# Expert activations turned by a transposing DMA instead of TensorE, with the second product two tiles behind

## The edit

The gelu of a tile is no longer transposed by TensorE. ScalarE and VectorE form the two fp16 halves from the unturned gelu in SBUF, side by side in `g_parts` (128 x 1024 fp16, 256 KB), and one transposing DMA, issued by ScalarE, writes all eight 128 x 128 blocks turned into `gT`. The second product of tile t-2 instead of t-1 now runs in step t, and the last step runs three of them in a row. ScalarE issues the DMA of tile t after it has weighed the bias of tile t, which waits for the eviction of tile t-2. On VectorE the low half comes ahead of the eviction. The waits for b1 and b2 use two existing semaphores in place of two of their own.

```diff
-        gelu_hi = w("gelu_hi", [P, 2, 4, P], F16)
-        gelu_lo = w("gelu_lo", [P, 2, 4, P], F16)
+        g_parts = w("g_parts", [P, 2, 2, FF], F16)
+        gT = w("gT", [P, 2, 2 * FF // P, P], F16)
...
             def second_product(t, at):
 
-                pe.wait_ge(S["g_lo"], t + 1)
+                pe.wait_ge(S[f"gT_in{t % 2}"], 16 * (t // 2 + 1))
                 if t > 0:
                     pe.wait_ge(S["y_evac"], t)
                 for k in range(4):
-                    gh, gl = gelu_hi[:, t % 2, k, :], gelu_lo[:, t % 2, k, :]
+                    gh, gl = gT[:, t % 2, k, :], gT[:, t % 2, 4 + k, :]
...
-            def turn_gelu(t):
-
-                pe.wait_ge(S["g_gelu"], t + 1)
-                if t > 0:
-                    pe.wait_ge(S["g_lo"], t)
-                for k in range(4):
-                    m = pe.matmul(ps[:, 5, k * P:(k + 1) * P], g32[:, t % 2, k * P:(k + 1) * P], ident[:],
-                                  start=True, stop=True, is_transpose=True)
-                m.then_inc(S["g_T"], 1)
...
-                if t == 1:
-                    turn_gelu(0)
-                if t > 0:
-                    second_product(t - 1, at[t - 1])
-                    turn_gelu(t)
-            second_product(MOE_TILES - 1, at[-1])
+                if t > 1:
+                    second_product(t - 2, at[t - 2])
+            for t in (MOE_TILES - 2, MOE_TILES - 1):
+                second_product(t, at[t])
...
+            def turn_gelu(t):
+
+                act.wait_ge(S["g_lo"], t + 1)
+                if t > 1:
+                    act.wait_ge(S["y_ready"], t - 1)
+                act.dma_start_transpose(out=gT[:, t % 2], in_=g_parts[:, t % 2].rearrange("p a d -> p (a d)"))\
+                    .then_inc(S[f"gT_in{t % 2}"], 16)
+
             def expert_tile(t):
                 if t + 1 < MOE_TILES:
                     turned(t + 1)
                 act.wait_ge(S["g_biased"], t + 1)
                 act.activation(g32[:, t % 2, :], g_in[:, t % 2, :], ACT.Gelu).then_inc(S["g_gelu"], 1)
+                if t > 1:
+                    act.wait_ge(S[f"gT_in{t % 2}"], 16 * (t // 2))
+                act.wait_ge(S["g_gelu"], t + 1)
+                act.activation(g_parts[:, t % 2, 0, :], g32[:, t % 2, :], ACT.Copy, scale=SX).then_inc(S["g_hi"], 1)
                 at = tile_value(act, tile_p, t)
                 if t > 1:
                     act.wait_ge(S["y_evac"], t - 1)
                 act.activation(b2_cw[:, t % 2, :], b2s[:, ds(at, 1), :].rearrange("p a d -> p (a d)"), ACT.Copy,
                                scale=cw_slot[:, t:t + 1]).then_inc(S["b2_weighed"], 1)
-                act.wait_ge(S["g_T"], t + 1)
-                act.activation(gelu_hi[:, t % 2].rearrange("p k n -> p (k n)"), ps[:, 5, :], ACT.Copy, scale=SX)\
-                    .then_inc(S["g_hi"], 1)
+                turn_gelu(t)
...
-                if t > 0:
-                    weighted(t - 1)
+                if t > 1:
+                    dve.wait_ge(S[f"gT_in{t % 2}"], 16 * (t // 2))
                 dve.wait_ge(S["g_hi"], t + 1)
-                dve.scalar_tensor_tensor(gelu_lo[:, t % 2].rearrange("p k n -> p (k n)"), ps[:, 5, :], SX,
-                                         gelu_hi[:, t % 2].rearrange("p k n -> p (k n)"), ALU.mult, ALU.subtract)\
-                    .then_inc(S["g_lo"], 1)
+                dve.scalar_tensor_tensor(g_parts[:, t % 2, 1, :], g32[:, t % 2, :], SX, g_parts[:, t % 2, 0, :],
+                                         ALU.mult, ALU.subtract).then_inc(S["g_lo"], 1)
+                if t > 1:
+                    weighted(t - 2)
 
             turned(0)
             dve.wait_ge(S["experts_made"], 1)
             for t in range(MOE_TILES):
                 expert_tile(t)
+            weighted(MOE_TILES - 2)
             weighted(MOE_TILES - 1)
```

More of the change, by code:

```diff
@@ L333, in program @@
             r_before experts_made r_1h nodes_ready nodes_made xg_in0 xg_in1 xg_in2 xg_in3 prep_hi prep_lo
-            ew_in eb1_in eb2_in w_made x_T xT_hi xT_lo g_ready g_biased g_gelu g_T g_hi g_lo y_ready y_evac yo_out0 yo_out1
+            ew_in w_made x_T xT_hi xT_lo g_ready g_biased g_gelu g_hi g_lo gT_in0 gT_in1 y_ready y_evac yo_out0 yo_out1
             x1_plus e_w e_x prep_step passed res_in0 res_in1 res_out0 res_out1 rows_out0
@@ L528, in expert_load @@
                              expert_w[8 * e:8 * e + 8].rearrange("b p d -> p b d")).then_inc(S["ew_in"], 16)
-                sp.dma_start(b1s[:, (e + 1) % SLOTS, :], b1[e].partition_broadcast(P)).then_inc(S["eb1_in"], 16)
+                sp.dma_start(b1s[:, (e + 1) % SLOTS, :], b1[e].partition_broadcast(P)).then_inc(S["block_io0"], 16)
             def expert_made(e):
-                sp.dma_start(b2s[:, (e + 1) % SLOTS, :], b2[e].partition_broadcast(P)).then_inc(S["eb2_in"], 16)
+                sp.dma_start(b2s[:, (e + 1) % SLOTS, :], b2[e].partition_broadcast(P)).then_inc(S["block_io1"], 16)
                 sp.wait_ge(S["ew_in"], 16 * (e + 1))
-                sp.wait_ge(S["eb1_in"], 16 * (e + 1))
-                sp.wait_ge(S["eb2_in"], 16 * (e + 1))
+                for k in range(2):
+                    sp.wait_ge(S[f"block_io{k}"], prep_full(PREPS + e + 1))
                 sp.sem_inc(S["w_made"], 1)
```

## The computation

```python
logits = flat @ router_w.T + router_b
topk_vals, topk_idx = jax.lax.top_k(logits, TOP_K)
topk_w = jax.nn.softmax(topk_vals, axis=-1)
out = jnp.zeros_like(flat)
for e in range(n_exp):
    cw = jnp.sum(jnp.where(topk_idx == e, topk_w, 0.0), axis=-1)
    y = jax.nn.gelu(flat @ w1[e].T + b1[e], approximate=False)
    y = y @ w2[e].T + b2[e]
    out = out + y * cw[:, None]
```

## Baseline

| what | value |
|---|---|
| time, median of 3 (lowest to highest) | 1768.4 us (1767.85 to 1770.37) |
| the profiled execution's own time | 1766.27 us |
| its span in the profile | 1764.8 us |
| TensorE matmul busy | 1681.1 us, 95% of the span |
| VectorE busy | 969.7 us, 55% |
| ScalarE busy | 538.5 us, 31% |
| GpSimd busy | 464.4 us, 26% |
| second product, its three matmul lines (L1251, L1252, L1253) | 216 each, 379 ns by the record |

### Its profile

The page is one execution under the profiler, slowest core; times in us unless marked ns, Lnnn a source line. Parts: engine busy times, 40 slices in busy tenths (PEclk is TensorE's granted clock), DMA queues, the critical chain, the costliest instruction groups (busy, mean ns, idle before and its releaser), DMA issues.

```text
span 1764.8 us, 26581 instructions
## 1 busy us (share of the span) xinstructions
PE 1681.1 (95%) x9268; PEld 869.1 (49%) x9268; DVE 969.7 (55%) x1910; ACT 538.5 (31%) x721; POOL 464.4 (26%) x424
## 2 busy tenths in 40 slices
PE   8999999999999999999999999999999899999970
PEld 4454444444455544455555554444445555555530
DVE  6666877866567743478784554434334433333326
ACT  4442332334346520133331234311111122222215
POOL 2211111148854457600000000013322122212213
PEclk9999999999999999999999999999999999999995
DMA  6210110144301024411123676745656587589336
GB/s 245 76 48 25 48 48 25 48 142 145 108 25 48 24 96 145 125 30 43 69 78 121 213 253 252 258 171 196 213 215 251 201 292 218 160 267 307 81 56 238
DMA packets 72353, 247.34 MB, mean 140 GB/s; under 512 B 11969, under 2 KB 12225, under 8 KB 72257
## 3 DMA queue, kind: packets, MB, share of 16 engines
q1 hardware_dynamic: 47920, 173.77, 27.7%
q0 software_dynamic: 24336, 72.29, 14.3%
HBM read 166.03 MB, written 79.99 MB: 139 GB/s over the span
## 4 chain that ended last, share of the span: by engine, by line
PE 83%; POOL 5%; DVE 4%; DMA 3%; issue 2%; ACT 1%; SPq 0%; DVEq 0%; ACTq 0%; POOLq 0%
PE ps L828 15%; PE ps L829 15%; PE ps L830 15%; PE ps L1085 5%; POOL bucket_rows L631 4%; PE ps L838 3%; PE ps L1237 3%; PE ps L1238 2%; PE ps L1239 2%; PE ps L1173 2%; PE ps L1174 2%; PE ps L1064 2%; PE ps L1069 2%; PE ps L1251 2%; PE ps L1253 2%; PE ps L1252 2%
## 5 line engine op out<-in xcount | busy, mean ns | idle before, releaser
L828 PE MATMUL ps<-wslot,act_hi 128*128 128x512 f16 x1280 | 485.5, 379 | 2.5 <-DVE wslot L1578 1.5
L829 PE MATMUL ps<-wslot,act_hi 128*128 128x512 f16 x1280 | 485.4, 379 | 0.0
L830 PE MATMUL ps<-wslot,act_lo 128*128 128x512 f16 x1280 | 485.3, 379 | 0.0
L830 PEld LDWEIGHTS ps<-wslot,act_lo 128*128 128x128 f16 (+1 forms) x1280 | 125.3, 98 | 151.3 <-issue 0.3
L828 PEld LDWEIGHTS ps<-wslot,act_hi 128*128 128x128 f16 (+1 forms) x1280 | 125.4, 98 | 141.9 <-issue 1.8
L829 PEld LDWEIGHTS ps<-wslot,act_hi 128*128 128x128 f16 (+1 forms) x1280 | 125.3, 98 | 139.2 <-issue 0.5
L631 POOL DMA_INDIRECT bucket_rows<-pay,idx x157 | 174.6, 1112 | 46.8 <-issue 46.0
L624 POOL TENSOR_TENSOR nrm<-ssq,half_pow 128x8 f32<-128x8 f32 x40 | 77.1, 1928 | 236.2 <-DVE ssq L1826 235.9
L795 POOL DMA_INDIRECT sums<-yo,sum_i x27 | 42.9, 1589 | 257.6 <-DVE yo L2204 238.7
L1578 DVE SCALAR_TENSOR_TENSOR wslot<-stage,wslot 128x1024 f16<-128x1024 f32 (+1 forms) x72 | 84.9, 1220 | 11.8 <-ACT wslot L1299 11.7
L1299 ACT ACTIVATE wslot<-stage 128x1024 f32 (+1 forms) x72 | 72.0, 1045 | 52.2 <-PE ps L830 33.0
(11 more groups left out here) (331 smaller groups left out, 2817.3 us busy)
## 6 DMA issues: line engine op xcount, KB each, us to landing
stage<-in_weights SPq DMA_DIRECT2D x72, 512.0 KB, 4.3
expert_slots<-expert_w SPq DMA_DIRECT2D x8, 4096.0 KB, 19.1
z_prep_in<-in_weights SPq DMA_DIRECT2D x20, 512.0 KB, 5.6
expert_w<-z_prep_out SPq DMA_DIRECT2D x20, 512.0 KB, 3.0
f_prep_in<-in_weights SPq DMA_DIRECT2D x18, 512.0 KB, 9.7
expert_w<-f_prep_out SPq DMA_DIRECT2D x18, 512.0 KB, 5.2
agg_prep_in<-in_weights SPq DMA_DIRECT2D x16, 512.0 KB, 6.5
expert_w<-agg_prep_out SPq DMA_DIRECT2D x16, 512.0 KB, 5.7
```

The costliest lines, as they stand in the source:

```text
L828: pe.matmul(ps[:, b, :], lh, w_at(s, pos, 0, 0, 512), start=(pos == 0), stop=False)
L829: pe.matmul(ps[:, b, :], lh, w_at(s, pos, 1, 0, 512), start=False, stop=False)
L830: m = pe.matmul(ps[:, b, :], ll, w_at(s, pos, 0, 0, 512), start=False, stop=(pos == KC - 1))
```

## A guess before measuring

TensorE was taken to bound the expert stage, working without a gap; -11.9 + 1.1 + 1 + 1.6 gave about -8 us, so 1761 us, range 1755 to 1792.

## On the chip

The edit cost 2.7% of the run time.

The changed kernel took 1814.3 us (median of 4, 1811.3 to 1819.8) beside 1768.1 us of the kernel before (1765.9 to 1770.4): ratio 1.027, 95% interval 1.0256 to 1.0283. It is slower by 46 us; the forecast was 1761 us, with 1792 as the upper bound.

The account below looks back on a forecast made before the run.

Parts of the forecast that it names:

- The gain: Expert stage: four fp32 transposes removed from TensorE shorten each of 27 tiles by 0.44 us, 11.9 us in all.
- The start and the end: Tile 2's wait for xT_lo replaces one for gelu_lo, about 1.1 us; last second products' eviction waits add 1.6 us.
- some 14 us to land: Expert stage, steady state: estimated time for the transposing DMA before its reader starts; no row, nothing in the sum.
- the rival: Transposing DMA shares its way with expert loads: five loads each stall TensorE 8 us, about 1800 us; slower given 0.34.
- Half clock after a wait: First products after tile 2's wait for xT_lo may run at half clock once, at up to 1.7 us.

## Looking back

### Why the prediction was wrong

The main cause of the 46 us: four of the 27 transposing DMAs are released by the very eviction that releases a bulk load (an expert's 4 MB, or the 5 MB of x1in for the part after the experts) and are issued within 0.2 us of it. They hardly move in their first 5 us, and then move about one packet for each packet of the load. All four landed after 24 to 26 us, against 3.1 us for the quickest. For three of them TensorE stood 9.1 to 9.6 us each time, 28.2 us in all, and ran at half clock after it; the fourth was hidden behind a wait for weights. With the transposing DMA left out and the second product reading the unturned halves, the kernel took 1777.2 us instead of 1814.3: 37 us, about the 28.2 us and some 8 us of half clock together. With only half of the data turned, in half the packets, it took 1781.0 us in a single run and TensorE waited 1.6 us for the transposing DMA; with the loads begun some 5 us later it took 1796.3 us, with 2.7 us of waits for the transposing DMA but longer ones for the weights. The smaller cause is the lag, the second product two tiles behind instead of one: alone, in the kernel before, it cost 17 us, above all by a later load of weights.

Point by point:

- The gain, four transposes off TensorE for 0.44 us a tile, 11.9 us in all: right. An undisturbed tile fell from 11.67 to 11.24 us, some 11.7 us in all.
- The start and the end, about 1.1 and 1.6 us: right. Tile 2 waited 2.54 us for the low half of its turned rows (xT_lo) in place of 1.51 us for that of the gelu (gelu_lo); at the end two waits of 1.58 us for the eviction replaced one of 1.64 us.
- That the transposing DMA has some 14 us to land and makes it: this step failed. The slack was about 16 us (25.13 us to landing less the wait of 9.12), but the time to land had no row and stood at nothing in the sum; what the DMA shares the engines with, and when both start, was left to the rival, a copy held up behind each of five loads. The rival's price, 8 us a load, was of the right size (9.1 to 9.6 us), though its 1800 us lay outside the stated range, which ended at 1792. But three loads did it, and its reason, waiting behind the load, was not quite right. Only 19 packets of the transposing DMA went beside 317 of the load in the first 5.6 us, but then in one stretch of 6 us 250 went beside 243 of the load, in the next 384 beside 382. A transfer of 256 KB in 1056 packets thus lasted about as long here as one of 4 MB in 1024. The Trainium skill, in "DMA: Bandwidth & Descriptors", section "Queues, rings and completion order", states that each DMA engine takes turns between its queues at the granularity of a packet. The trace agrees with that from 5.6 us on, with the counts just given.
- What the lag does to the loads was not in the sum at all, and this was the second failure. A slot comes free when the second product of its expert's last tile is evicted, so two tiles of lag instead of one begin each load a tile later. One load had no slack in the kernel before: TensorE waited 1.69 us for it. It now waited 14.54 us, 12.9 us more, somewhat over the 11.2 us of a tile. The lag alone, put into the kernel before, made that wait 13.0 us and the kernel 1783.8 us.
- Half clock after a wait was put at up to 1.7 us, once. It came five more times (after the wait of 2.54 us and the four of 9 to 15 us) and cost, by the granted clock in the 6 us behind each, about 1.6 us the first time and 2.5 to 2.9 us the others, some 12 us in all. The rows show 16 matmuls in 6.1 us at a granted clock of 0.53 after a wait of 9.12 us, near the lower of the two levels (1.2 GHz), then 29 in 6.0 us at 1.00.

The stage, from its first matmul to the start of its last, grew from 323.8 to 370.9 us, by 47.1: -11.7 for the transposes (27 times 0.435), +28.2 for the transposing DMA, +12.9 for the weights, +1.0 and +1.5 at start and end, +2.0 for gathers that came late, and some 12 for half clock make 46.

What stays open: why a transposing DMA that is issued with a load moves hardly a packet in its first 5 us, and why the issue of a transposing DMA held ScalarE's queue for 9.4 to 10.3 us whenever the one before had been issued together with a load. The long issue was seen at all four meetings, and not above 2.1 us in the kernel with later loads, but nothing was run to find what either waits for.

### What to carry to other kernels

Price a DMA beside bulk traffic by its packets, not by its bytes, and look for events that release both at once: here a transfer of 256 KB in small packets took as long as one of 4 MB that it met. Ahead of deepening a pipeline, look for what is freed at its far end; a wait of 1.7 us for a load in the old trace was the sign that this load had no slack, and a tile of lag was then paid in full, 12.9 us. A long new wait on TensorE can cost more than itself: here each of the four of 9 us and more brought 2.5 to 2.9 us of half clock behind it.

### What was not expected of the hardware

The transposing DMA of 128 x 1024 fp16 in SBUF went in 1056 packets of some 248 bytes, landed in 3.1 us at its quickest, and took 25 us beside a 4 MB load. Issued with the load, it moved 19 packets in the first 5.6 us, and then as many as the load. Its issue took 1.25 us of ScalarE's queue in the median, but four times 9.4 to 10.3 us, each time while the one before, issued together with a load, was still in flight; with the loads begun 5 us later the longest issue took 2.1 us, though one DMA landed only after 20.6 us, when the next had long been issued.
